# Layer 0 of a two-layer token mixer: scores over 128 and 64 channels with the mask joined to the row maximum, class experts between the dense pairs, both feed-forwards unrolled

## The chip, the core and the metric

The kernel runs on one core of one Trainium2 chip. The metric is the device time of one execution in microseconds. An execution's span runs from its first to its last instruction on the engines; the execution's time is a little longer. The engines are TensorE (PE, with its weight loads shown as PEld), VectorE (DVE), ScalarE (ACT), GpSimd (POOL) and SyncE (SP, which issues most of the loads and stores).

## The reference

There are 32 images of 128 tokens with 192 channels. Four stages each add to `h`:

```
h = tok(x)                       # depthwise convolution over 7 tokens, 192x192 product, layer norm, relu
h = h + attn0(layernorm(h))      # 12 heads over all 192 channels, causal
h = h + ffn0(layernorm(h))       # 192 -> 768 -> 192 with gelu; the first 6 tokens go to pairs of 5 experts
h = h + attn1(layernorm(h))      # 12 heads of 16 channels
h = h + ffn1(layernorm(h))       # 192 -> 768 -> 192 with gelu
```

The change touches `attn0` and the two feed-forwards. In `attn0` the queries and the keys are the same tensor, scaled per head:

```
xn = layernorm(x) * ln_w
Q = xn[:, None] * W_qk[None, :, None, :]              # 12 heads, 192 channels each
attn = softmax(where(causal, Q @ Q.T / sqrt(192), -inf))
out = (attn @ (xn - avg_wte)) * N_reg;  out = out.reshape(..., 12 * 192) @ W_o.T
```

In `ffn0` token i of the six class tokens takes two paths `gelu(tok @ A1[a] + b) @ A2[c] + b2` with a softmax gate that keeps the larger of the two; the other 122 tokens take the dense path.

## The kernel before, in words

The program is four phases, one after the other, with a barrier between them: `mixing_phase` (tok and attn0 together), `feed_forward_phase` for layer 0, `attention_phase`, and `feed_forward_phase` for layer 1. Each engine has its own hand-written order inside a phase, and semaphores tie them together. `h` stays in SBUF as 128 tokens by 32 images by 192 channels.

**Mixing.** One step per image, written out in Python, 32 of them. Work on three images runs in one step: the scores of image k, the convolution and first layer norm of image k+2, the transposes of image k+1, the attention product of image k-1. The order in step k is:

- PE (L560 to L640): `scores(k)`, `transpose_probs(k-1)`, `pointwise(k+2)`, `transpose_xn(k+1)`, `value_products(k)`, `attend(k-1)`. The scores are held as three banks of four heads (128 by 512 each). A bank gets three products in a row: the mask by an identity (L595), then two halves of 96 channels in fp32 (L598). An fp32 product shows as two records in the trace, an fp32r product as one.
- DVE (`step` of the vector block, L370 on): `add_to_h(k-2)` (L367), then three times a piece of the convolution (L305) and one `row_max` (L356: one maximum over a bank, four heads at once), then `take_xs` (L346), `ln1_a` (L310 to L314), `scale_0` (L350), `ln1_b` (L318, L321), `ln2_a` (L327 to L331), `ln2_b` (L336), `inverse_sum` (L361, L363) and `low_part` (L341). The convolution pieces stop after step 25, when the last image has been convolved.
- POOL: two accumulating loads of the vocabulary table (L241, in the first 24 steps), `rstd_1` (L245), `scale_1` (L253), `rstd_2` (L249), `normalise` (L258).
- ACT: the exponentials of a bank (L498, four heads, each an activation and a read of its sum), the copies out of PSUM (L486, L492, L505), `relu` (L478), `high_part` (L482).

`xn` is held as an fp32r high part (ACT) and an fp32r low part (DVE). `xt` is the transposed `xn`, 96 channels by 2 by 128 tokens; `ys` is `xt` times the squared head weights, the first 96 channels scaled on DVE, the others on POOL. `row_max` gives the negated maximum that ACT takes as the bias of the exponential.

**Feed-forward.** 16 pairs of images. Step u on PE is `transpose_x(u+2)`, `hidden(u+1)` into three banks, `project(u)`; DVE, ACT and POOL hold the norms, gelu, splits and sums around it. Steps 0 and 1 and the last four stand in Python, the ten between in a hardware loop (`Fori`, two steps per turn) on PE, DVE, ACT and POOL. In layer 0 all work of the class tokens stands at one place, after the loop and ahead of step 12 (`BREAK`): transposes (L1182), logits (L1195), `class_experts` with 60 hidden products (L1211) into the three hidden banks and then the second products (L1219, L1224). DVE takes the logits and the gates there (`class_gates`) and the results (`class_results`); PE waits for `res_ready` before it projects step 12.

## Time and profile before

| what | value |
|---|---|
| three runs | 1137.36, 1139.64, 1140.38 us; median 1139.64 us |
| the profiled execution | 1140.29 us |
| its span | 1138.5 us, mean granted TensorE clock 0.964 |
| busy in the span | PE 1057.2 us (93%), DVE 848.1 (74%), ACT 597.2 (52%), POOL 387.7 (34%) |
| mixing | 0 to about 622 us |
| feed-forward, layer 0 | about 622 to 804 us |
| attention, layer 1 | about 804 to 1004 us |
| feed-forward, layer 1 | about 1004 to 1138.5 us |

The profiled execution lies 0.65 us above the median. A busy share is a mean over stages with different limits, so the table says which engine works most and not what a change of one stage is worth. The timeline of one step shows who waits for whom. In these rows the start of a record matters more than its length: records of one engine overlap, so the spacing of two starts is what an instruction costs its engine.

### The profile page before, as it was taken

Reading aid. Unit: us, or ns where it says so; the run is one execution under the profiler, and the core shown is the slowest. Engines: PE = TensorE matmul, PEld = TensorE weight load, DVE = VectorE, ACT = ScalarE, POOL = GpSimd, SP = SyncE. Lnnn points to the kernel's source line nnn. Section 1 sums busy time; section 2 is a strip of 40 time slices with the busy share of each in tenths; the row PEclk is TensorE's granted clock in tenths of the full one; section 3 lists DMA queues with packets and bytes.
Section 4 is the critical chain, followed back from the end, with each engine's and each line's share of the span. In section 5 each row is a group of like instructions: output and inputs, shape, how many; then the busy total and the mean of one; then the engine's idle time right before and its main releaser. Section 6 shows DMA issues by size and latency. Waiting matters only on the chain. (4 is left out here: it accounts for less than half of the span.)

```text
span 1138.5 us, 21380 instructions
## 1 busy us (share of the span) xinstructions
PE 1057.2 (93%) x8036; PEld 893.7 (78%) x8036; DVE 848.1 (74%) x1610; ACT 597.2 (52%) x1762; POOL 387.7 (34%) x280
## 2 busy tenths in 40 slices
PE   2799999999999999999995799999699999969998
PEld 1467778778777787777864799989588888869998
DVE  7878778887888878876788899805477777558884
ACT  1564655646546455465552555624256676546554
POOL 2546555555565554543534222200200022011110
PEclk9899999999999999999999799859799999989999
DMA  9953544535445354000000900000200000000001
GB/s 213 221 112 60 108 84 83 111 62 105 89 79 111 70 97 84 1 1 1 1 1 3 236 1 0 0 1 5 64 3 2 3 3 3 2 1 29 28 21 35
DMA packets 25026, 60.73 MB, mean 53 GB/s; under 512 B 3190, under 2 KB 16107, under 8 KB 24556
## 3 DMA queue, kind: packets, MB, share of 16 engines
q0 software_dynamic: 7056, 38.54, 17.6%
q1 hardware_dynamic: 17884, 21.02, 7.6%
q8 instruction: 57, 0.93, 0.3%
q14 instruction: 29, 0.24, 0.1%
HBM read 56.11 MB, written 3.15 MB: 52 GB/s over the span
## 5 line engine op out<-in xcount | busy, mean ns | idle before, releaser
L498 ACT ACTIVATE probs<-s_ps,nmax 128x128 f32<-128x128 f32 x384 | 134.4, 372 | 141.0 <-DVE nmax L356 141.0
L598 PE MATMUL s_ps<-ys,xt 96*128 96x512 f32 x384 | 183.5, 600 | 0.0
L619 PE MATMUL ring<-w,xs 128*128 128x512 f32 (+1 forms) x640 | 165.1, 380 | 1.5 <-ACT probs_t L492 1.5
L619 PEld LDWEIGHTS ring<-w,xs 128*128 128x128 f32 x640 | 115.7, 192 | 25.3 <-ACT probs_t L492 1.7
L625 PE MATMUL o_ps<-g,probs_t 128*128 128x192 f32 x768 | 130.2, 326 | 1.0 <-ACT probs_t L492 1.0
L1076 ACT ACTIVATE gf_f<-hid_ps_f,b 128x256 f32<-128x256 f32 x192 | 79.4, 464 | 94.0 <-PE hid_ps_f L1155 91.0
L1153 PE MATMUL hid_ps_f<-xs_f,w 128*128 128x256 f32 x768 | 122.1, 291 | 6.2 <-DVE xs_f L924 6.2
L598 PEld LDWEIGHTS s_ps<-ys,xt 96*128 96x128 f32 x384 | 73.9, 192 | 67.1 <-issue 63.0
L625 PEld LDWEIGHTS o_ps<-g,probs_t 128*128 128x128 f32 x768 | 124.3, 190 | 1.2 <-issue 1.2
L245 POOL TENSOR_TENSOR rstd<-mv,nhalf 128x1 f32<-128x1 f32 x32 | 61.1, 1910 | 183.4 <-DVE mv L314 183.4
L1153 PEld LDWEIGHTS hid_ps_f<-xs_f,w 128*128 128x128 f32 x768 | 108.6, 197 | 6.8 <-issue 3.7
L258 POOL TENSOR_TENSOR probs<-probs,rinv 128x1536 f32<-128x1536 f32 x32 | 88.1, 2752 | 51.2 <-DVE rinv L363 51.1
L505 ACT ACTIVATE g<-ring 128x512 f32<-128x512 f32 (+1 forms) x160 | 84.9, 551 | 24.5 <-PE ring L620 20.8
L863 POOL TENSOR_TENSOR rstd_f<-mv_f,nhalf 128x2 f32<-128x2 f32 x32 | 29.1, 910 | 193.6 <-DVE mv_f L907 193.6
L253 POOL TENSOR_TENSOR ys<-xt,wqk 96x1536 f32<-96x1536 f32 x32 | 90.9, 2842 | 9.8 <-ACT xt L486 9.8
L341 DVE SCALAR_TENSOR_TENSOR xn<-hc,rstd,xn 128x192 fp32r<-128x192 f32 x32 | 88.6, 2770 | 3.5
L930 DVE TENSOR_TENSOR gl_f<-gf_f,gh_f 128x512 fp32r<-128x512 f32 x96 | 73.7, 792 | 21.0 <-ACT gh_f L1081 18.1
L1449 ACT ACTIVATE probs_t_a<-bank_a 128x384 f32<-128x384 f32 x128 | 55.6, 490 | 62.4 <-PE bank_a L1510 62.3
L498 ACT ACTIVATION_READ_ACCUMULATOR probs<-s_ps,nmax 128x1 f32 x384 | 81.2, 212 | 0.0
L1375 DVE TENSOR_REDUCE nmax_a<-bank_a 128x3 f32<-128x384 f32 x128 | 62.5, 551 | 20.3 <-PE bank_a L1495 20.3
L305 DVE SCALAR_TENSOR_TENSOR conv<-x_pad,taps,conv 96x512 f32<-96x512 f32 (+1 forms) x108 | 73.7, 699 | 4.4 <-ACT conv L512 4.4
L321 DVE SCALAR_TENSOR_TENSOR ypre<-ytmp,rstd,ln_b 128x192 f32<-128x192 f32 x32 | 74.4, 2326 | 1.1
(190 smaller groups left out, 2163.7 us busy)
## 6 DMA issues: line engine op xcount, KB each, us to landing
wte_acc<-in_wte POOLq DMA_DIRECT2D x49, 768.0 KB, 9.7
cls_a<-in_a SPq DMA_DIRECT2D x10, 576.0 KB, 12.7
out<-h SPq DMA_DIRECT2D x16, 192.0 KB, 2.0
x_pad<-in_x SPq DMA_DIRECT2D x2, 1152.0 KB, 26.5
raw<-in_ffn_w SPq DMA_DIRECT2D x4, 384.0 KB, 7.8
g<-in_w_o SPq DMA_DIRECT2D x1, 1152.0 KB, 9.0
g<-in_w_o SPq DMA_DIRECT2D x2, 576.0 KB, 12.3
probs<-in_w_o SPq DMA_DIRECT2D x1, 1152.0 KB, 17.4
```

The source lines that it names most:

```text
L253: nc.gpsimd.tensor_tensor(ys[:, 1], xt[q][:, 1, None, :].to_broadcast([DC, H, L]), wqk[:, 1, :, None].to_broadcast([DC, H, L]), ALU.mult). ...
L258: nc.gpsimd.tensor_tensor(probs[:, q], probs[:, q], rinv[:, q, :, None].to_broadcast([L, H, L]), ALU.mult).then_inc(probs_ready, 1)
L305: nc.vector.scalar_tensor_tensor(dst, x_pad[:, c, first:last, t:t + L], taps[:, c, t:t + 1], dst, ALU.mult, ALU.add).then_inc(conv_step, 1)
L321: nc.vector.scalar_tensor_tensor(ypre[:], ytmp[:], rstd1[:, q:q + 1], ln_b[:], ALU.mult, ALU.add).then_inc(ypre_ready, 1)
L341: nc.vector.scalar_tensor_tensor(xn[q][:, D:2 * D], hc[:, q], rstd2[:, q:q + 1], f32(xn[q][:, 0:D]), ALU.mult, ALU.subtract).then_inc(xn_l ...
L498: ins = nc.scalar.activation(probs[:, q, i, :], s_ps[:, j, L * (i % HG):L * (i % HG) + L], ACT.Exp, bias=nmax[:, q, i:i + 1], accum_out=rs ...
L505: nc.scalar.activation(g[q][:, lo:hi], ring[G_BANK[j]][:, 0:hi - lo], ACT.Copy).then_inc(bank_free[G_BANK[j]], 1)
L598: ins = nc.tensor.matmul(s_ps[:, j, :], xt[q][:, c, :], ys[:, c, HG * j:HG * j + HG, :].rearrange("p h l -> p (h l)"), start=False, stop=( ...
L619: nc.tensor.matmul(ring[b][:, 0:hi - lo], stack[i], w5[:, i, lo:hi], start=(i == 0), stop=False)
L625: ins = nc.tensor.matmul(o_ps[:, 0:D], probs_t[:, j, :], g[q][:, D * j:D * j + D], start=(j == 0), stop=(j == H - 1))
L1076: ins = nc.scalar.activation(gf[:, c, :], hid_ps[i][:, T2 * (c % 2):T2 * (c % 2) + T2], ACT.Gelu, bias=b1[:, c:c + 1])
L1153: nc.tensor.matmul(bank[:, at:at + T2], w1[:, s, cols], xs[q][:, s % 3, :], start=(s == 0), stop=False)
```

## The change

The scores now run over 128 channels and then over the other 64. `xn` gets two more blocks of columns, which hold channels 128 to 191 twice, in high and low parts, so that the transposes put these 64 channels on partitions 0 to 63 and again on 64 to 127. ACT and DVE each issue one more instruction per image for that. `ys` is 128 partitions by 12 heads (DVE); `ys_half` is 128 partitions by 8 heads (POOL): four heads on each half, and four more, of which the lower half is used. PE issues three products over 128 channels and then three over 64 channels, on the lower, the upper and the lower half of the partitions. The mask is not a product any more: `row_max` adds it to each head and takes the minimum in one instruction (the head weights are negated, so the scores are negative and the mask is +1e30), writes the masked scores back to PSUM, and ACT takes the exponential with scale -1.

```
@@ mixing_phase, DVE
             def row_max(k, q, j):
                 dve.wait_ge(s_ready, 3 * k + j + 1)
-                nc.vector.tensor_reduce(nmax[:, q, HG * j:HG * j + HG], s_ps[:, j, :].rearrange("p (h l) -> p h l", l=L),
-                                        AX.X, ALU.max, negate=True).then_inc(nmax_ready, 1)
+                for i in range(HG):
+                    head = s_ps[:, j, L * i:L * i + L]
+                    ins = nc.vector.tensor_tensor_reduce(head, head, mask[:], 1.0, 3e38, ALU.add, ALU.min,
+                                                         nmax[:, q, HG * j + i:HG * j + i + 1])
+                ins.then_inc(nmax_ready, 1)
             def low_part(k, q):
-                dve.wait_ge(xn_hi, k + 1)
+                dve.wait_ge(xn_hi, 2 * k + 2)
...
+                nc.vector.scalar_tensor_tensor(twice(xn[q], 1), hc[:, q, None, L:D].to_broadcast([L, 2, 64]),
+                                               rstd2[:, q:q + 1], f32(twice(xn[q], 0)), ALU.mult,
+                                               ALU.subtract).then_inc(xn_lo, 1)
@@ POOL
             def scale_1(k, q):
-                nc.gpsimd.tensor_tensor(ys[:, 1], xt[q][:, 1, None, :].to_broadcast([DC, H, L]),
-                                        wqk[:, 1, :, None].to_broadcast([DC, H, L]), ALU.mult).then_inc(ys1_ready, 1)
+                nc.gpsimd.tensor_tensor(ys_half[:], xt[q][:, 1, None, :].to_broadcast([L, 2 * HG, L]),
+                                        wqk[:, 1, 0:2 * HG, None].to_broadcast([L, 2 * HG, L]),
+                                        ALU.mult).then_inc(ys1_ready, 1)
@@ ACT, step
-                exps(k, q, 0)
-                exps(k, q, 1)
                 if back1:
                     take_probs_t(k - 1)
+                exps(k, q, 0)
                 if ahead1:
                     take_xt(k + 1, 1 - q)
-                exps(k, q, 2)
+                exps(k, q, 1)
                 for j in range(5):
                     take_g(k, q, j)
+                    if j == 1:
+                        exps(k, q, 2)
@@ PE, scores
                 for j in range(3):
                     if k > 0:
                         pe.wait_ge(exp_ready, 3 * k - 2 + j)
-                    nc.tensor.matmul(s_ps[:, j, :], identr[:], maskr[:, None, :].to_broadcast([L, HG, L]),
-                                     start=True, stop=False)
-                    for c in range(2):
...
+                    nc.tensor.matmul(s_ps[:, j, :], xt[q][:, 0, :],
+                                     ys[:, HG * j:HG * j + HG, :].rearrange("p h l -> p (h l)"), start=True, stop=False)
+                for j, (at, lo) in enumerate(((0, 0), (64, 0), (0, HG))):
+                    nc.tensor.matmul(s_ps[:, j, :], xt[q][at:at + 64, 1, :],
+                                     ys_half[at:at + 64, lo:lo + HG, :].rearrange("p h l -> p (h l)"), start=False,
+                                     stop=True).then_inc(s_ready, 1)
```

SP issues eleven instead of seven small loads first, because the second half of the head weights comes in four pieces. In the feed-forwards every `Fori` over pairs becomes a Python loop (SP's loop that stores the output stays). In layer 0 the class block at step 12 is gone. Its transposes stand after `project(1)`, its logits after `project(2)`, one half of an expert's hidden product ahead of and one behind `project(u)` in steps 3 to 7, the three-way second product (`class_low`) after `project(8)` and the other one (`class_high`) after `project(9)`. All of these go through the one bank `cls_ps`; the second products no longer use `out_ps`. SP loads the small tensors and the five first expert matrices ahead of the five second ones.

```
@@ feed_forward_phase, PE
             def step(u, q, ahead2, ahead1):
...
                 if ahead1:
                     hidden(u + 1, 1 - q)
-                if isinstance(u, int) and u == BREAK and first:
-                    pe.wait_ge(res_ready, 1)
+                unit = 2 * (u - UNIT0)
+                if first and 0 <= unit < 2 * NEXP:
+                    class_hidden(unit)
                 project(u, q)
+                if first and u == UNIT0 - 2:
+                    transpose_classes()
+                if first and u == UNIT0 - 1:
+                    class_logits()
+                if first and 0 <= unit < 2 * NEXP:
+                    class_hidden(unit + 1)
+                if first and u == LOW_AT:
+                    class_low()
+                if first and u == HIGH_AT:
+                    class_high()
@@ ACT
+            def class_gelu(i):
+                e, half = i // 2, i % 2
+                n = 2 * B if e < Q else R
+                act.wait_ge(c_hid_in_bank, i + 1)
...
             def step(u, q, ahead3, ahead1):
+                unit = 2 * (u - UNIT0)
+                units = first and 0 <= unit < 2 * NEXP
+                if first and 0 <= unit - 2 < 2 * NEXP:
+                    class_gelu(unit - 1)
@@ DVE
-            with dve.Fori(0, (BREAK - 2) // 2) as it:
...
+            for u in range(2, NPAIR):
+                step(u, u % 2, u + 4 < NPAIR, u + 3 < NPAIR, u + 2 < NPAIR, u + 1 < NPAIR, True)
+                if first and u == UNIT0 - 1:
+                    dve.wait_ge(xt_in_bank, 1)
+                    nc.vector.tensor_copy(xt[:].rearrange("p c t r -> p (c t r)"), xt_ps).then_inc(xt_ready, 1)
+                    class_logits()
+                if first and u == UNIT0:
+                    class_shift()
+                if first and u == UNIT0 + 2:
+                    class_gates()
+                if first and u == LOW_AT:
+                    class_low()
+                if first and u == HIGH_AT:
+                    class_high()
```

Three places show how the order moves. The first is DVE in a mixing step, from the end of one image's low part to the first row maximum of the next. Before:

```order
L341 SCALAR_TENSOR_TENSOR xn<-hc,rstd,xn 128x192
L367 TENSOR_TENSOR h<-o_ps,h 128x192
L305 SCALAR_TENSOR_TENSOR conv<-x_pad,taps,conv 96x512
L356 TENSOR_REDUCE nmax<-s_ps 128x4
L305 SCALAR_TENSOR_TENSOR conv<-x_pad,taps,conv 96x512
```

And in the changed kernel, where the instruction that reads and writes the scores and the read of its result are named ISA:

```order
L351 SCALAR_TENSOR_TENSOR xn<-hc,rstd,xn 128x192
L353 SCALAR_TENSOR_TENSOR xn<-hc,rstd,xn 128x128
L383 TENSOR_TENSOR h<-o_ps,h 128x192
L315 SCALAR_TENSOR_TENSOR conv<-x_pad,taps,conv 96x512
L371 ISA s_ps,nmax<-s_ps,mask 128x128
L371 ISA nmax 128x1
```

One reduction of a bank has become four such pairs, so an image has twelve pairs where it had three reductions, and there is one more low part per image.

The second place is PE's scores in the same step, up to the transposes of the probabilities. Before:

```order
L595 MATMUL s_ps<-maskr,identr 128x512
L598 MATMUL s_ps<-ys,xt 128x512 x2
L595 MATMUL s_ps<-maskr,identr 128x512
L598 MATMUL s_ps<-ys,xt 128x512 x2
L595 MATMUL s_ps<-maskr,identr 128x512
L598 MATMUL s_ps<-ys,xt 128x512 x2
L608 MATMUL ring<-ident,probs 128x128 x12
```

And now:

```order
L614 MATMUL s_ps<-ys,xt 128x512 x3
L617 MATMUL s_ps<-ys_half,xt 128x512 x3
L626 MATMUL ring<-ident,probs 128x128 x12
```

The three mask products are gone, and the second half of every bank's sum has moved behind the first half of all three.

The third place is PE at the class tokens of layer 0. Before, between the loop and step 12:

```order
L1182 MATMUL cls_ps_f<-ident,c_xf_f 96x96 x4
L1195 MATMUL cls_ps_f<-cls_gw,xt_f 96x12 x4
L1211 MATMUL hid_ps_f<-xt_f,cls_a 128x64 x36
L1211 MATMUL hid_ps_f<-xt_f,cls_a 128x96 x24
L1219 MATMUL out_ps_f<-cls_a,hid_q_f 96x192 x6
L1224 MATMUL cls_ps_f<-cls_a,hid_t_f 32x192 x18
```

And now, around the projection of step 3 (six products are one half of an expert):

```order
L1255 MATMUL cls_ps_f<-xt_f,cls_a 128x64 x6
L1207 MATMUL out_ps_f<-w,gh_f 128x384 x12
L1213 MATMUL out_ps_f<-w,gl_f 128x192 x12
L1255 MATMUL cls_ps_f<-xt_f,cls_a 128x64 x6
L1181 MATMUL x_ps_f<-identr,xn_f 128x128 x6
```

The block of 60 hidden products has become ten groups of six, two in each of steps 3 to 7, with dense work ahead of and behind each.

## Rows read from the trace of the kernel before

**Rows 1.** Windows: stretch, its length, busy us (instructions) by engine, granted clock, DMA
```profile
74.10:585.20 511.10, 511.08 (x2520) 393.71 (x2520) 402.00 (x588) 277.75 (x1023) 269.69 (x158) 1.00 0.35 67
622.00:731.10 109.10, 99.06 (x762) 98.16 (x763) 98.72 (x225) 66.08 (x137) 32.01 (x32) 0.93 0.27 62
731.10:775.50 44.40, 42.56 (x230) 38.02 (x229) 4.99 (x22) 10.31 (x33) 0.21 (x1) 0.65 0.00 1
...
733.30:758.90 25.60, 25.59 (x120) 25.35 (x120) 2.83 (x19) 9.51 (x30) 0.00 (x0) 0.50 0.00 1
```

**Rows 2.** Timeline, PE, one mixing step: start us, us, engine, line, operation
```profile
287.73 0.80 PE L595 MATMUL s_ps<-maskr,identr 128*128 128x512 f32 x1
...
289.68 0.79 PE L595 MATMUL s_ps<-maskr,identr 128*128 128x512 f32 x1
...
295.84 1.10 PE L619 MATMUL ring<-w,xs 128*128 128x512 f32 x4
...
297.00 1.10 PE L619 MATMUL ring<-w,xs 128*128 128x512 f32 x4
```

**Rows 3.** Timeline, DVE, the same mixing step and the start of the next
```profile
288.84 0.34 DVE L367 TENSOR_TENSOR h<-o_ps,h 128x192 f32<-128x192 f32 x1
289.10 0.73 DVE L305 SCALAR_TENSOR_TENSOR conv<-x_pad,taps,conv 96x512 f32<-96x512 f32 x1
289.76 0.68 DVE L356 TENSOR_REDUCE nmax<-s_ps 128x4 f32<-128x512 f32 x1
290.36 0.73 DVE L305 SCALAR_TENSOR_TENSOR conv<-x_pad,taps,conv 96x512 f32<-96x512 f32 x1
...
294.47 0.56 DVE L346 CAST xs<-ring 128x384 fp32r<-128x384 f32 x1 [1.51 <-PE ring L575]
...
295.60 0.15 DVE L314 TENSOR_SCALAR mv<-mv 128x1 f32<-128x1 f32 x1
295.67 1.75 DVE L350 TENSOR_TENSOR ys<-xt,wqk 96x1536 f32<-96x1536 f32 x1
...
298.33 2.46 DVE L321 SCALAR_TENSOR_TENSOR ypre<-ytmp,rstd,ln_b 128x192 f32<-128x192 f32 x1
...
303.63 2.93 DVE L341 SCALAR_TENSOR_TENSOR xn<-hc,rstd,xn 128x192 fp32r<-128x192 f32 x1
306.49 0.35 DVE L367 TENSOR_TENSOR h<-o_ps,h 128x192 f32<-128x192 f32 x1
```

**Rows 4.** Timeline, POOL's scaling of the second 96 channels in that step
```profile
297.82 2.75 POOL L253 TENSOR_TENSOR ys<-xt,wqk 96x1536 f32<-96x1536 f32 x1
```

**Rows 5.** Timeline, ACT, two exponentials and a read of the sum between
```profile
290.83 0.36 ACT L498 ACTIVATE probs<-s_ps,nmax 128x128 f32<-128x128 f32 x1
291.08 0.20 ACT L498 ACTIVATION_READ_ACCUMULATOR probs<-s_ps,nmax 128x1 f32 x1
291.17 0.36 ACT L498 ACTIVATE probs<-s_ps,nmax 128x128 f32<-128x128 f32 x1
```

**Rows 6.** Timeline, PE, the second products of the class experts
```profile
763.94 4.82 PE L1224 MATMUL cls_ps_f<-cls_a,hid_t_f 128*32 128x192 f32 x36
768.69 2.19 PE L1219 MATMUL out_ps_f<-cls_a,hid_q_f 128*96 128x192 f32 x12
770.81 4.80 PE L1224 MATMUL cls_ps_f<-cls_a,hid_t_f 128*32 128x192 f32 x36
775.54 0.70 PE L1141 MATMUL x_ps_f<-identr,xn_f 128*128 128x128 f32 x6
```

**Rows 7.** Timeline, layer 0 at step 2: PE's next transposes, DVE's class norm
```profile
655.86 0.70 PE L1141 MATMUL x_ps_f<-identr,xn_f 128*128 128x128 f32 x6
...
657.80 0.66 DVE L958 TENSOR_SCALAR c_xf_f<-cls_tok,c_mv_f,c_rstd_f 96x192 f32<-96x192 f32 x2
```

**Rows 8.** Timeline, PE in attention: products on groups of 32 partitions
```profile
901.81 0.95 PE L1495 MATMUL bank_a<-kt_a,qt_a 32*128 32x128 f32 x24
902.58 0.90 PE L1510 MATMUL bank_a<-qm_a,kt_a 32*128 32x128 f32 x24
```

More of the change, by code:

```diff
@@ L889, in _ @@
                 add_b2(4)
-            with pool.Fori(0, (NPAIR - 6) // 2) as it:
-                for q in range(2):
-                    rstd_of(it * 2 + (6 + q), q)
-                    if first:
-                        add_b2(it * 2 + (5 + q))
+            for u in range(6, NPAIR):
+                rstd_of(u, u % 2)
+                if first:
+                    add_b2(u - 1)
             if first:
@@ L1123, in _ @@
             step(1, 1, True, True)
-            with act.Fori(0, (BREAK - 2) // 2) as it:
-                for q in range(2):
-                    step(it * 2 + (2 + q), q, True, True)
-            if first:
-                act.wait_ge(cls_in, 16 * (2 * NEXP + 7))
-                class_experts()
-            for u in range(BREAK, NPAIR):
+            for u in range(2, NPAIR):
                 step(u, u % 2, u + 3 < NPAIR, u + 1 < NPAIR)
@@ L1248, in _ @@
             step(1, 1, True, True)
[L1249 to L1256 removed]
+            for u in range(2, NPAIR):
                 step(u, u % 2, u + 2 < NPAIR, u + 1 < NPAIR)
```

222 lines of the change are left out of this document (117 added, 105 removed).

## Prediction

> **What bounds the kernel now.** I read the windows by stage first [rows 1]. In the 511.1 us of the mixing's steady steps PE is busy for 511.08 us, at full clock: there PE sets the time. Layer 0's feed-forward is close to that (99 of 109 us, with its start in it). Then comes a hole: from 731.10 to 775.50 us, 44.4 us at a mean clock of 0.65, PE works on the class tokens alone and does no dense pair. So two places can give time, and each has another limit behind it.
>
> For the mixing I then read one step engine by engine. The steady stretch holds 29 steps, 17.6 us each. In PE's timeline [rows 2] a bank of scores comes every 1.95 us (287.73 to 289.68). Five fp32r products of 512 columns take 1.16 us (295.84 to 297.00), 0.23 us each; so a bank is 0.23 us for the mask and four records of 0.43 us for the two fp32 products. In DVE's timeline [rows 3] the step is 17.65 us too (288.84 to 306.49), and only one idle time belongs to PE: 1.51 us ahead of the copy at 294.47. Without it that copy would start 0.60 us after the last reduction started, as 0.60 lies between 289.76 and 290.36; so the wait costs 1.59 us of spacing. **DVE is only 1.59 us from being the bound itself.** The reader should see this in the rows: everything else in DVE's step is work, or waits for POOL that are part of DVE's own chain. The two long records are such waits: the addition at 298.33 takes 2.46 us while POOL's scaling [rows 4] runs, and the low part at 303.63 takes 2.93 us, ending as late as that because POOL is normalising. Additions of that width take 0.34 us elsewhere [rows 3].
>
> **The change part by part: mixing, PE.** The three mask products go: 3 x 0.23 = 0.70 us. The products over 64 channels are three instead of three over 96, but the first two lie on different halves of the partitions. If those run side by side, 2 records of 0.43 us go, 0.86 us; if not, nothing goes. The trace has the nearest case in attention [rows 8]: 24 records on four groups of 32 partitions take 0.77 us, 0.032 each, though one of 128 columns, in proportion to the 512-column record of 0.43 us, would take 0.107. So I take the 0.86. I give 0.2 us back for changing the shape of the array twice. PE alone would then need 17.65 - 0.70 - 0.86 + 0.2 = 16.29 us a step (17.15 without the overlap).
>
> **Mixing, DVE.** Its chain without the idle time is 17.65 - 1.59 = 16.06 us. Three reductions at 0.60 go: -1.80. The extra low part is narrower than the addition that takes 0.26 us from start to start (288.84 to 289.10): +0.26. POOL's scaling runs over 8 instead of 12 head blocks, 2.75 us becoming 1.83 in proportion and a little more with a fixed part; the addition behind it is released some 0.80 earlier: -0.80. That leaves 13.72 us plus twelve pairs of the new instruction and its read. **The pair is the unknown price.** No row shows it. The main instruction reads PSUM and a tensor in SBUF like the addition at 288.84, 192 columns in 0.26 us; for 128 columns that is between 0.17 (in proportion) and 0.26 (no saving). A read of a result costs ACT 0.09 us from start to start (291.08 to 291.17) [rows 5], and DVE's own small operations start 0.07 us apart (295.60 to 295.67). So a pair costs 0.24 to 0.35 us. I take the middle, 0.29, since neither end is nearer to it. Twelve pairs are then 3.48 us and DVE's step is 17.20 us: DVE becomes the bound, and the step gains 0.45 us instead of PE's 1.36. At 0.24 it is 16.60, at 0.35 it is 17.92.
>
> The extra high part on ACT is a copy of the kind that takes 0.36 us [rows 5]; ACT is busy 277.75 of 511 us, so it is covered, and the low part behind it waits for POOL's normalising anyway. If POOL were faster, that 0.36 us would show. ACT's new order lets it empty the transposed probabilities first; with DVE as the bound nobody waits for that. PE will now stand idle about a microsecond a step, ahead of the third value product, because its bank is freed by DVE's late copy.
>
> The sum: 24 of the 29 steady steps hold convolution pieces, 24 x 0.45 = 10.8 us gained. In the last five they are gone (DVE is then two microseconds below PE), so PE stays the bound: 5 x about 1.3 = 6.5 us gained. Two opening steps and the last row maxima, where DVE already sets the pace, lose 3 x (3.48 - 1.80 - 0.80 + 0.26) = 3.4 us. The four more loads ahead of the large ones on SP's queue are small; I count nothing for them, as the large ones are needed only after the first images' norms. **Mixing: -13.9 us.**
>
> **Layer 0's feed-forward.** The 44.4 us go. In their place PE gets, between dense products: the transposes and the logits, at most the 2.2 us that lie ahead of the hidden products now; the hidden products, 25.6 us at clock 0.50 [rows 1], so 12.8 us at full clock with dense work around them; the second product of the wide kind, 12 records in 2.12 us (768.69 to 770.81), twice, 4.2 us; and the three-way one. That took 4.75 and 4.73 us for 36 records [rows 6], 9.5 us. Its new order goes round the three groups of columns in turn; at 0.177 us a record alone and three at a time 72 records are 4.2 us, and I take 4.8, since the groups of 32 in rows 8 come within a tenth of such an ideal. New waits: PE's transposes of the class tokens stand ahead of the transposes at 655.86, and DVE's class norm ends at 657.80 + 0.66 = 658.46 [rows 7]: 2.6 us. A step later PE's logits wait until DVE is through its last low part and has copied the transposed classes; I put 0.8 us on that (0 to 2.7). Behind DVE's waits for the logits stand its additions to `h`, needed only after the next transposes and hidden products, 4 us later. In steps 3 to 7 PE's step grows by 2.6 us, and DVE's gates and ACT's gelu fit into that. Sum: 2.2 + 12.8 + 4.2 + 4.8 + 2.6 + 0.8 = 27.4. **-17.0 us**, with bounds of -23 (no new wait) and -11 (three-way product as before, all waits).
>
> The loops that become straight code gain nothing that I can see: PE has no gap in a pair. All together 1140.3 - 13.9 - 17.0 = 1109.4 us against the profiled execution, which is 0.65 us above the median: 1109 us.
>
> **A rule against it.** In rows 3 DVE's next instruction starts before the last one has ended (the copy at 294.47 lasts 0.56, and operations behind small ones follow after 0.07 while these last 0.15). The Trainium skill, in "VectorE: DVE Perf Modes", section "The DRAIN you can't avoid", says that the next operation does not start until the pipeline is empty, and its rules for authors ask for fewer operations. By that rule four pairs in place of one reduction lose; the rows speak against it for plain operations, but none of them reads an accumulator. It is the second rival below.
>
> **The rivals.** (a) *The mixing gives nothing.* A pair costs 0.32 to 0.385 us, and what PE gains DVE spends. For it: 13.72 + 12 x 0.33 = 17.68, the old step. Against it: that is the upper part of the bounds. At 0.35 the 24 steps lose 6.5 us, the five gain 6.5, the rest loses 5.6, and with layer 0's 17.0 the time is 1129. The same time comes out if PE's clock falls at one of the new waits: the class block ran for about 31 us (2 x 0.35 x 44.4) at half clock behind less than a microsecond of waiting. (b) *The pair does not overlap*, and the kernel is slower. The place is DVE's row maximum; the read of the result waits until the main instruction has ended. Then a pair is 0.28 (the 0.34 us addition, scaled by half of the way) plus a read of 0.15, 0.43 us; the step is 18.88, 24 steps lose 29.5, the rest loses 8.5, and against 6.5 and 17.0 gained the time is 1155. It decides from 0.385 us a pair, where all sums to zero. For it: a maximum over a row is only known at the end of the row. Against it: ACT does the same with its sum, and its next exponential starts 0.34 us after the last [rows 5], less than the exponential itself lasts. (c) *PE stays the bound*: a pair of 0.22 us or less, or POOL holding DVE up less than now. Then 29 steps gain 1.36, and the time is about 1085. Against it: 0.22 is less than the bare addition at 0.26.
>
> **How the numbers follow.** Forecast (pair 0.24 to 0.32 us, DVE the bound): chance 0.58, 1093 to 1120 us. Rival (a): 0.17, 1120 to 1140, of which 0.03 is within 0.3%. Rival (b): 0.13, of which 0.01 is within 0.3%. Rival (c): 0.12, about 1085. A measurement of this kernel can tell about 0.3% (3.4 us) from no change. Faster is 0.58 + 0.14 + 0.12 = 0.84, the same 0.04, slower 0.12. The range of 1092 to 1141 leaves out rival (c) but for its upper edge and most of rival (b).
>
> **What would show it.** In the profile after: the new pair at about 0.29 us from start to start; DVE without idle time behind its last row maximum, and a short idle time of PE in each step instead; steady steps of 17.2 us, and of 16.3 in the last five; banks' second products of 64 channels with the second starting beside the first; no stretch of layer 0 without dense pairs, ten groups of class products of 1.3 us, and a wait of 2 to 3 us on PE behind the second projection. A pair above 0.385 us would make the forecast wrong in sign, one below 0.22 in size.

## The result and the profile after

The changed kernel takes 1091.63 us (median of 4 runs, 1089.72 to 1094.46) where the kernel before took 1138.81 on the same chip: ratio 0.9588, 95% interval 0.9561 to 0.9614. That is 47.2 us less. The forecast was 30.6 less (1109), with a range that ended at 1092, so the time lies just below it. The profiled execution took 1092.50 us, its span is 1090.7.

The starts of DVE's first scaling (one per image) and of PE's transposes cut both traces at the same places:

| stretch | before, us | after, us | difference | forecast |
|---|---|---|---|---|
| start to the third image's scaling | 64.56 | 69.86 | +5.3 | +2.3 |
| 24 steps with convolution | 425.24 | 397.30 | -27.9 | -10.8 |
| five steps without | 86.99 | 80.74 | -6.3 | -6.5 |
| from there to layer 0's first transposes | 50.14 | 50.32 | +0.2 | +1.1 |
| layer 0, first to last transposes | 156.17 | 136.82 | -19.3 | -17.0 |
| attention and layer 1, to its last transposes | 331.91 | 332.21 | +0.3 | 0 |

Windows of the changed kernel, columns as in [rows 1]: the 24 steps, the five, and layer 0's steps with hidden halves of the class experts.

```profile
69.86:467.16 397.30, 397.30 (x2018) 300.78 (x2017) 342.26 (x1034) 231.56 (x875) 208.93 (x139) 1.00 0.46 88
467.16:547.90 80.74, 80.74 (x413) 61.55 (x412) 62.09 (x199) 44.78 (x173) 35.05 (x20) 1.00 0.00 1
...
642.71:693.00 50.29, 50.29 (x418) 50.29 (x417) 32.91 (x88) 32.86 (x83) 9.90 (x10) 1.00 0.00 1
```

PE is busy without a gap in all three, at full clock. The ends of PE's records are modelled, so a short wait of PE can hide in such a row; which engine sets the pace of a mixing step is settled by the experiments below. In the third, class products run at a granted clock of 1.00, where [rows 1] had 0.50 for the same products in a block of their own.

One steady step. PE's timeline, the scores (in place of [rows 2]):

```profile
307.78 2.74 PE L614 MATMUL s_ps<-ys,xt 128*128 128x512 f32 x6
310.45 1.98 PE L617 MATMUL s_ps<-ys_half,xt 64*128 64x512 f32 x6
312.36 1.53 PE L626 MATMUL ring<-ident,probs 128*128 128x128 f32 x12
```

The scores take 2.67 us over 128 channels and 1.91 over 64, 4.58 together; three banks of 1.95 were 5.85. That is 1.27 us less. The first two products over 64 channels do run side by side. Two lines of the same step, cut by the narrow windows 309.9 to 311.5 and 310.9 to 310.98, hold two records of 128 channels in a row and the first two of 64:

```profile
309.50 1.02 PE L614 MATMUL s_ps<-ys,xt 128*128 128x512 f32 x2
```

```profile
310.45 0.70 PE L617 MATMUL s_ps<-ys_half,xt 64*128 64x512 f32 x2
```

DVE's timeline of the same step (in place of [rows 3]), from one scaling to the next:

```profile
301.44 1.75 DVE L363 TENSOR_TENSOR ys<-xt,wqk 128x1536 f32<-128x1536 f32 x1
...
304.10 1.59 DVE L331 SCALAR_TENSOR_TENSOR ypre<-ytmp,rstd,ln_b 128x192 f32<-128x192 f32 x1
...
308.83 2.64 DVE L351 SCALAR_TENSOR_TENSOR xn<-hc,rstd,xn 128x192 fp32r<-128x192 f32 x1 [0.41 <-ACT xn L499]
311.40 0.34 DVE L353 SCALAR_TENSOR_TENSOR xn<-hc,rstd,xn 128x128 fp32r<-128x128 f32 x1
...
312.58 0.28 DVE L371 CUSTOM_DVE_ANT_0 s_ps<-s_ps,mask 128x128 f32<-128x128 f32 x1
312.80 0.13 DVE L371 DVE_READ_ACCUMULATOR2_ANT nmax<- 128x1 f32 x1
312.80 0.32 DVE L371 CUSTOM_DVE_ANT_0 s_ps<-s_ps,mask 128x128 f32<-128x128 f32 x1
...
313.54 0.74 DVE L315 SCALAR_TENSOR_TENSOR conv<-x_pad,taps,conv 96x512 f32<-96x512 f32 x1
...
316.78 0.54 DVE L359 CAST xs<-ring 128x384 fp32r<-128x384 f32 x1
...
317.97 1.75 DVE L363 TENSOR_TENSOR ys<-xt,wqk 128x1536 f32<-128x1536 f32 x1
```

The reader should see four things. The step is 16.53 us. Four pairs take 0.96 us (312.58 to 313.54), 0.24 each; the read of one result and the next main instruction start at the same time. The copy of `xs` at 316.78 follows at once, where it waited 1.51 us before. And the addition at 304.10 is 0.87 us shorter than its 2.46 in [rows 3], because POOL's scaling, the answer to [rows 4], is shorter:

```profile
303.59 1.89 POOL L262 TENSOR_TENSOR ys_half<-xt,wqk 128x1024 f32<-128x1024 f32 x1
```

DVE's waits over the 24 steps: all belong to its own chain through POOL and ACT, none to PE.

```profile
DVE hc L346 <- POOL rstd L258: 15.9, 24, 0.7
DVE ytmp L328 <- POOL rstd L254: 11.0, 24, 0.5
DVE stats L337 <- ACT h L494: 10.3, 24, 0.4
DVE xn L351 <- ACT xn L499: 9.8, 24, 0.4
```

Layer 0, PE's timeline (in place of [rows 6, 7]): class transposes, logits, the first hidden half, the three-way product and the wide one.

```profile
628.97 0.54 PE L1222 MATMUL cls_ps_f<-ident,c_xf_f 96*96 96x96 f32 x4 [2.77 <-DVE c_xf_f L982]
...
637.86 0.85 PE L1236 MATMUL cls_ps_f<-cls_gw,xt_f 96*96 96x12 f32 x8 [0.84 <-DVE xt_f L1088]
...
642.71 1.45 PE L1255 MATMUL cls_ps_f<-xt_f,cls_a 96*128 96x64 f32 x12
643.97 2.33 PE L1207 MATMUL out_ps_f<-w,gh_f 128*128 128x384 f32 x12
...
697.03 4.10 PE L1266 MATMUL cls_ps_f<-cls_a,hid_t_f 128*32 128x192 f32 x72
701.07 0.70 PE L1181 MATMUL x_ps_f<-identr,xn_f 128*128 128x128 f32 x6
...
708.62 4.06 PE L1275 MATMUL cls_ps_f<-cls_a,hid_q_f 128*96 128x192 f32 x24
712.39 0.76 PE L1181 MATMUL x_ps_f<-identr,xn_f 128*128 128x128 f32 x6
```

The two forecast waits are there, 2.77 and 0.84 us. A hidden half takes 1.26 us, the three-way product 4.04 for 72 records and the wide one 3.77 for 24.

The opening lost time. SP's queue issues the loads of `w_o` later than before; first before, then after:

```profile
7.39 1.71 SPq L228 DMA_DIRECT2D g<-in_w_o  x3
9.15 0.59 SPq L228 DMA_DIRECT2D probs<-in_w_o  x1
```

```profile
5.43 2.47 SPq L229 DMA_DIRECT2D wqk<-in_w_qk  x4
...
10.04 1.70 SPq L237 DMA_DIRECT2D g<-in_w_o  x3
11.78 1.24 SPq L237 DMA_DIRECT2D probs<-in_w_o  x1
```

In this execution the last of them lands 21.7 us after its issue (17.4 before), so near 33.5 us where it was 26.6. ACT splits `w` from it and DVE waits for ACT, in DVE's timeline after:

```profile
35.69 2.56 DVE L444 TENSOR_TENSOR w<-g,w 128x2304 fp32r<-128x2304 f32 x1 [5.56 <-ACT w L566]
```

### The profile page after: what moved, and what is told of

It reads as the page before. It is cut to its first block and busy times, and to the rows that moved or that the text cites. A ratio compares the mean times of both kernels' runs of the same rounds, so it can differ in the third digit from the quotient of the medians.

```text
span 1090.7 us, 21455 instructions
## 1 busy us (share of the span) xinstructions
PE 1003.3 (92%) x7940; PEld 844.7 (77%) x7940; DVE 847.3 (78%) x2313; ACT 596.9 (55%) x1794; POOL 358.8 (33%) x280
## 5 line engine op out<-in xcount | busy, mean ns | idle before, releaser
L516 ACT ACTIVATE probs<-s_ps,nmax 128x128 f32<-128x128 f32 x384 | 140.9, 430 | 7.9 <-DVE nmax L371 7.9
L510 ACT ACTIVATE probs_t<-ring 128x512 f32<-128x512 f32 x96 | 50.6, 598 | 147.2 <-PE ring L626 147.2
L254 POOL TENSOR_TENSOR rstd<-mv,nhalf 128x1 f32<-128x1 f32 x32 | 55.4, 1732 | 172.6 <-DVE mv L324 172.6
L516 ACT ACTIVATION_READ_ACCUMULATOR probs<-s_ps,nmax 128x1 f32 x384 | 103.7, 270 | 0.0
L371 DVE CUSTOM_DVE_ANT_0 s_ps<-s_ps,mask 128x128 f32<-128x128 f32 x384 | 98.6, 316 | 5.4 <-PE s_ps L617 5.4
L954 DVE TENSOR_TENSOR gl_f<-gf_f,gh_f 128x512 fp32r<-128x512 f32 x96 | 70.6, 746 | 33.6 <-ACT gh_f L1117 31.6
L614 PE MATMUL s_ps<-ys,xt 128*128 128x512 f32 x192 | 89.6, 604 | 3.6 <-POOL ys_half L262 2.7
L351 DVE SCALAR_TENSOR_TENSOR xn<-hc,rstd,xn 128x192 fp32r<-128x192 f32 x32 | 79.9, 2497 | 12.3 <-ACT xn L499 12.3
L524 ACT ACTIVATE g<-ring 128x512 f32<-128x512 f32 (+1 forms) x160 | 87.9, 617 | 0.5 <-PE ring L638 0.5
L1207 PE MATMUL out_ps_f<-w,gh_f 128*128 128x384 f32 x384 | 72.8, 337 | 3.0 <-DVE h L963 3.0
## 6 DMA issues: line engine op xcount, KB each, us to landing
g<-in_w_o SPq DMA_DIRECT2D x2, 576.0 KB, 14.4
probs<-in_w_o SPq DMA_DIRECT2D x1, 1152.0 KB, 21.7
```

Source lines behind the costliest of these rows:

```text
L351: nc.vector.scalar_tensor_tensor(xn[q][:, D:2 * D], hc[:, q], rstd2[:, q:q + 1], f32(xn[q][:, 0:D]), ALU.mult, ALU.subtract).then_inc(xn_l ...
L371: ins = nc.vector.tensor_tensor_reduce(head, head, mask[:], 1.0, 3e38, ALU.add, ALU.min, nmax[:, q, HG * j + i:HG * j + i + 1])
L516: ins = nc.scalar.activation(probs[:, q, i, :], s_ps[:, j, L * (i % HG):L * (i % HG) + L], ACT.Exp, bias=nmax[:, q, i:i + 1], scale=-1.0, ...
L524: nc.scalar.activation(g[q][:, lo:hi], ring[G_BANK[j]][:, 0:hi - lo], ACT.Copy).then_inc(bank_free[G_BANK[j]], 1)
L614: nc.tensor.matmul(s_ps[:, j, :], xt[q][:, 0, :], ys[:, HG * j:HG * j + HG, :].rearrange("p h l -> p (h l)"), start=True, stop=False)
L1207: nc.tensor.matmul(out_ps[:, i, 0:2 * D], gh[q][:, c, t], w2[:, c].rearrange("f s d -> f (s d)"), start=(c == 0), stop=False, skip_group_c ...
```

## The experiments

The theory from the two traces: in the mixing DVE became the bound, as forecast, but with pairs of 0.24 us, which leaves DVE and PE almost level; layer 0's block is spread and keeps the clock; the opening loses to SP's queue.

**The two parts apart.** Two kernels join one part of the change with the other part as before. `mix_only` is the changed kernel with this function of the kernel before, `ffn_only` the kernel before with it from the changed one:

```
def feed_forward_phase(nc, io, keep, layer):
    ...
```

> The mixing of the changed kernel with the feed-forwards of the kernel before. Theory: the two parts add up, and the mixing's part is what the traces show between the first score and layer 0's first transposes: 24 steps of 16.54 us for 17.65, five of 16.46 for 17.59, and about 5 us lost in the opening, 28.7 us in all. So 1138.8 - 28.7 = 1110 us (1107 to 1113), with steps of 16.54 us. Rival: a piece of the gain needs the other part (straight code, or PE's clock carried into layer 0); then this kernel and the one with the other part alone together gain less than 47 us by more than 4 us.

> The feed-forwards of the changed kernel with the mixing of the kernel before. Theory: layer 0 gains 19.3 us as in the two traces (156.17 us from its first transposes to its last before, 136.82 after), layer 1 nothing: 1138.8 - 19.3 = 1119.5 us (1117 to 1122). Rival, the forecast's terms: 17.0 us, 1121.8; rival, the straight code is worth something in layer 1 too: under 1117.

Measured: 1106.89 us (ratio 0.9724, 0.9708 to 0.9740) and 1123.32 (0.9862, 0.9846 to 0.9877), against 1138.52. The gains are 31.6 and 15.2 us, together 46.8 of 47.2: the parts add up and the rival falls. The expected gains were 28.7 and 19.3, and both times lie just outside their ranges (1107 to 1113 and 1117 to 1122); the traces say why for the most part. In the first the steps are 16.54 us as expected, but DVE's product on `w` waits 2.61 us instead of 5.56. In the second layer 0 takes 139.46 us and not 136.82, and 1123.32 is nearer to the 1121.8 of the forecast's terms than to 1119.5. The same 32 products behind the class transposes, in windows of this kernel and of the changed one:

```profile
659.13:664.74 5.61, 5.61 (x32) 5.61 (x32) 2.89 (x9) 2.42 (x6) 0.00 (x0) 0.60 0.00 0
```

```profile
629.81:633.42 3.61, 3.61 (x32) 3.61 (x32) 2.28 (x7) 2.12 (x5) 0.00 (x0) 1.00 0.00 0
```

Behind the same wait of 2.77 us the mean granted clock is 0.60 in the one, half clock (1.2 GHz) for most of the stretch, and 1.00 in the other (2.4 GHz), and that costs 2 us. The 156.17 us of layer 0 before is also the longest of three traces with the block: `mix_only` has 153.7, `unrolled_only` 153.9. So the 19.3 us come from two single traces, one long before and one short after; the times give 15.2.

**The loops alone.**

```diff
-            with pe.Fori(0, (BREAK - 2) // 2) as it:
+            for it in range((BREAK - 2) // 2):
```

This is done on PE, DVE, ACT and POOL of the kernel before.

> The kernel before with its feed-forward loops written out, and nothing else. Theory: PE has no gap in a dense pair before, so the time is that of the kernel before, 1138.8 within 2, and the class block stays at 44.4 us, the most of it at half clock. Rival: the loops cost something at their ends or hold an engine back ahead of the class block; then layer 0 is shorter by 2 us or more.

Measured: 1138.48 us, ratio 0.9996 (0.9986 to 1.0005). The straight code gains nothing by itself; it only lets class work stand between chosen steps. Layer 0's step with the class block is 50.45 us in this trace and 51.93 in that of before, where `mix_only`, with the loops, has 50.34.

**Which engine bounds the steady step.** DVE gets four more pairs per image:

```diff
                 ins.then_inc(nmax_ready, 1)
+                if j == 2:
+                    dve.wait_ge(nmax_ready, 3 * k + 1)
+                    for i in range(HG):
+                        nc.vector.tensor_tensor_reduce(spare[:, i, :], mask[:], mask[:], 1.0, 3e38,
+                                                       ALU.add, ALU.min, spare_min[:, i:i + 1])
```

> The changed kernel with four more pairs of DVE (on the mask alone, into spare tensors) behind each image's last row maximum. Theory: in the 24 steps with convolution DVE is the bound, PE only 0.08 us behind it; a pair costs 0.245 us, so DVE's step grows by 0.98 us to 17.5 and the 24 steps by 23.5 us, and PE shows idle time in each step; in the five steps without convolution DVE has two microseconds to spare and nothing is lost; 2 to 3 us more around them: 1091.6 + 26 = 1117 (1113 to 1121). Rival: PE is the bound and DVE has slack that the trace hides; then the step grows by less than 0.5 us and the time stays under 1104.

Measured: 1113.32 us (1112.55 to 1113.95). The steps with convolution are 17.38 us, 0.84 longer, and the five without it still take 80.75 us. DVE's timeline, from the first added pair to the copy behind the last:

```profile
309.37 0.28 DVE L379 CUSTOM_DVE_ANT_0 spare<-mask 128x128 f32<-128x128 f32 x1
309.58 0.07 DVE L379 DVE_READ_ACCUMULATOR2_ANT spare_min<- 128x1 f32 x1
...
310.21 0.55 DVE L361 CAST xs<-ring 128x384 fp32r<-128x384 f32 x1
```

and PE's timeline, the first value product behind that copy:

```profile
310.81 1.19 PE L644 MATMUL ring<-w,xs 128*128 128x512 f32 x4 [0.63 <-DVE xs L361]
```

Four pairs on SBUF take 0.84 us (309.37 to 310.21), and the step grows by exactly that. PE, which showed no gap, now waits for DVE's copy. So in the steps with convolution DVE is the bound; that a pair on SBUF is 0.21 and not 0.245 makes 24 x 0.14 = 3.4 us of the 3.7 by which the time is under the expected 1117.

**What a pair is made of, and where PE's own bound lies.**

```diff
+                if j == 2:
+                    ins = nc.vector.tensor_reduce(nmax[:, q, HG * j:HG * j + HG],
+                                                  s_ps[:, j, :].rearrange("p (h l) -> p h l", l=L), AX.X, ALU.min)
+                else:
...
+                        if j == 0:
                             ins = nc.vector.tensor_tensor_reduce(head, head, mask[:], 1.0, 3e38, ALU.add, ALU.min,
                                                                  nmax[:, q, HG * j + i:HG * j + i + 1])
+                        else:
+                            ins = nc.vector.tensor_tensor(head, head, mask[:], ALU.add)
```

> The changed kernel with three forms of DVE's row maximum: the first bank with the pairs as now, the second with a plain addition of the mask and no maximum, the third with one reduction over the four heads and no mask. It leaves out the causal mask of four heads and the row maxima of four others. Theory: the read of the result costs no time of its own, because it runs beside the next main instruction, so the four plain additions start 0.25 us apart like the four pairs; the reduction costs 0.60 as before, so DVE's step falls by about 0.4 us and PE becomes the bound at 16.46 us a step: the span falls by about 2 us and DVE shows idle time ahead of its copy of xs. Rival: the additions start 0.17 us apart (128 columns in proportion to 192 in 0.26), and each read costs 0.08; then DVE's step falls by about 0.7. A second rival on the bound: PE's records hide waits, and the step falls under 16.3.

DVE's timeline of one step:

```profile
373.83 0.30 DVE L376 CUSTOM_DVE_ANT_0 s_ps<-s_ps,mask 128x128 f32<-128x128 f32 x1 [0.35 <-PE s_ps L625]
...
374.05 0.33 DVE L376 CUSTOM_DVE_ANT_0 s_ps<-s_ps,mask 128x128 f32<-128x128 f32 x1
...
374.79 0.74 DVE L315 SCALAR_TENSOR_TENSOR conv<-x_pad,taps,conv 96x512 f32<-96x512 f32 x1
375.45 0.88 DVE L379 TENSOR_TENSOR s_ps<-s_ps,mask 128x128 f32<-128x128 f32 x4
376.25 0.74 DVE L315 SCALAR_TENSOR_TENSOR conv<-x_pad,taps,conv 96x512 f32<-96x512 f32 x1
376.90 0.68 DVE L370 TENSOR_REDUCE nmax<-s_ps 128x4 f32<-128x512 f32 x1
377.50 0.54 DVE L359 CAST xs<-ring 128x384 fp32r<-128x384 f32 x1
```

Four plain additions take 0.80 us (375.45 to 376.25), 0.20 each; the reduction takes 0.60 as before. So a pair is an addition plus 0.04: neither the theory (0.25, the read free) nor the rival (0.17 and 0.08) had it right; it lies between. On the bound: three early steps of this trace are 16.01 us, the later ones 16.46. DVE alone runs at 16.01 until it has caught up with PE; then it waits for PE's scores in every step (0.35 us at 373.83) and PE holds it at 16.46. So PE's own step is 16.46 us, and in the changed kernel DVE stands 0.08 above it. PE shows that as work and not as idle time: its value products take 5.36 us a step in the changed kernel and 5.29 here, means of ten steps. The time of the one execution is 1088.0.

**The overlap of the products over 64 channels.**

```diff
-                    nc.tensor.matmul(s_ps[:, j, :], xt[q][at:at + 64, 1, :],
-                                     ys_half[at:at + 64, lo:lo + HG, :]...
+                    nc.tensor.matmul(s_ps[:, j, :], xt[q][:, 1, :],
+                                     ys_half[:, lo:lo + HG, :]...
```

> The changed kernel with the three products over 64 channels run over all 128 rows, so that no two of them can lie side by side (the scores then hold other products). Theory: the six records then take 6 x 0.445 = 2.67 us where they take 1.91 now, so the overlap is worth 0.76 us a step; PE becomes the bound at 16.46 + 0.76 = 17.2 us, 29 steps lose 0.7 us, the span grows by 20 us to 1111. Rival: the half products take less time for another reason (64 rows in place of 96 or 128), with little or no overlap; then the six records stay near 1.9 us or between, and the span grows by less than 10 us.

PE's timeline of one step:

```profile
313.61 2.74 PE L614 MATMUL s_ps<-ys,xt 128*128 128x512 f32 x6
316.19 2.74 PE L617 MATMUL s_ps<-ys_half,xt 128*128 128x512 f32 x6
318.76 1.47 PE L626 MATMUL ring<-ident,probs 128*128 128x128 f32 x12
```

The six records take 2.57 us (316.19 to 318.76) in place of 1.91, so these six are 0.66 us cheaper over 64 rows; PE is the bound at 16.99 us a step, 0.53 above 16.46. The one execution took 1106.93 us; the span grows by 14.4 us, not 20. The overlap is real (the line at 310.45 above shows two records side by side), and the trace shows where the rest of the 0.66 goes. Without a change of shape the six records of 128 channels ahead take 2.58 us (313.61 to 316.19) where they took 2.67, and the transposes of the probabilities behind take 1.31 where they took 1.37. So the whole is worth 0.66 - 0.09 - 0.06 = 0.51 us.

**The opening.** First the four small loads moved behind those of `w_o`:

```diff
             sp.dma_start(wqk[:, 0, :], io["w_qk"][0:L]).then_inc(first_in, 16)
-            for at, heads in HALF_HEADS:
-                for i, lo in enumerate(heads):
-                    sp.dma_start(wqk[at:at + 64, 1, HG * i:HG * i + HG],
-                                 io["w_qk"][L:D, lo:lo + HG]).then_inc(first_in, 16)
...
                     sp.dma_start(raw[i][at:at + hi - lo], wo_v[lo:hi]).then_inc(w_in, 16)
+            for at, heads in HALF_HEADS:
+                for i, lo in enumerate(heads):
+                    sp.dma_start(wqk[at:at + 64, 1, HG * i:HG * i + HG],
+                                 io["w_qk"][L:D, lo:lo + HG]).then_inc(half_in, 16)
```

On DVE the squares of `wqk` move behind the first low part and wait there for `half_in`.

> The changed kernel with the four loads of half rows of w_qk moved behind the four loads of w_o on SP's queue, under a semaphore of their own, and the squares of w_qk computed after the first low part. Theory: the opening lost 5 to 6 us because these four hold SP's queue for 2.47 us ahead of the w_o loads, which then land about 7 us later (33.5 for 26.5 us) and let ACT and DVE wait; with them behind, the wait of DVE ahead of its product on w goes, the second scaling starts near 48 us for 53.6, and the time is 1086.5 (1084 to 1089). Rival: the w_o loads land late for another reason (other transfers, or the reading of w_o itself); then the wait stays and the time is 1091.6 within 2.

Measured: 1094.73 us (1092.33 to 1098.46; ratio 0.9615, 0.9594 to 0.9636), no gain: a miss. The last load of `w_o` was issued at 9.23 and landed 16.2 us later, near 25.4, and DVE's wait ahead of its product on `w` went to 0.18, as the theory says. But the small loads now queued behind it, and DVE waited for them instead:

```profile
26.61 0.18 DVE L433 TENSOR_TENSOR wqk<-wqk 128x20 f32<-128x20 f32 x1 [5.79 <-DMA wqk<-in_w_qk]
```

So from another engine's queue, at the head of ACT's program:

```diff
-                    sp.dma_start(wqk[at:at + 64, 1, HG * i:HG * i + HG],
+                    act.dma_start(wqk[at:at + 64, 1, HG * i:HG * i + HG],
```

> The changed kernel with the four loads of half rows of w_qk issued by ACT, which is idle until 5.2 us, and not by SP. Theory: what costs the opening is the 2.47 us that they hold SP's queue ahead of the loads of w_o; from ACT they are early as well and hold nobody, so w_o lands near 27 us, DVE's product on w starts near 31 us for 32.2 to 35.9, and the second scaling near 48.5 us for 50.7 to 53.8: 4 us less, 1087.5 (1085.5 to 1089.5). Rival: the small rows themselves delay the other transfers, whichever queue issues them; then w_o lands late as before and the time stays at 1091.6 within 2.

Measured: 1088.45 us (1086.67 to 1090.23; ratio 0.9568, 0.9550 to 0.9587). DVE's product on `w` starts at 30.96 behind a wait of 0.72, the second scaling is at 48.86. But the changed kernel itself, on the same chip, showed no wait there in its profile:

> The changed kernel itself, for the comparison with the three others on one chip. Theory: 1091.6 (1089 to 1094), the spread made by the opening (DVE's product on w waits 2 to 6 us for w_o, as the loads happen to land) and by the clock behind PE's wait for the class norm (layer 0 at 136.8 or 139.5 us). Rival: the spread lies elsewhere; then opening and layer 0 repeat within 0.5 us while the times differ by more.

Measured: 1089.85 us (1088.86 to 1093.66; ratio 0.9588, 0.9567 to 0.9608), with 24 steps in 397.09 us as always. In this execution the last load of `w_o` landed 13.9 us after its issue at 11.76, near 25.7, the product on `w` started at 30.32 with 0.18 of waiting, the second scaling at 48.23. Layer 0 took 138.99. So the loads of `w_o` land 14 to 22 us after the issue from one execution to the next, and a landing up to some 28 us costs nothing. The four small loads take 2.6 us of that margin. How long the wait is differs from one execution to the next, but that there is one is the rule: of the eight traces with the four loads ahead of `w_o` on SP's queue, seven show DVE's wait ahead of the product on `w`, 2.03 to 5.74 us, and only this one shows 0.18. The six traces in which they are not there show 0.18 five times and 0.72 once. So the wait comes with the place of the four loads. In the times, the gain of issuing them from ACT alone is not resolved, as the two intervals overlap.

**Layer 0's two waits.** First the class transposes alone, ahead of the next projection:

```diff
+                if first and u == UNIT0 - 1:
+                    transpose_classes()
                 project(u, q)
-                if first and u == UNIT0 - 2:
-                    transpose_classes()
```

> The changed kernel with the class tokens' transposes on PE ahead of the second dense projection and not behind the first. Theory: PE's 2.8 us of waiting for DVE's class norm ahead of these transposes is the one avoidable wait of layer 0, and PE reaches the new place after the norm has ended; nothing else comes later, so 1091.6 - 2.8 = 1088.8 (1087.5 to 1090.5). Rival: the wait moves, because DVE's copy of the transposed classes and with it the logits come later; then PE waits 2 to 3 us longer ahead of the logits, and the time stays at 1091.6.

Measured: 1089.53 us (ratio 0.9562, 0.9549 to 0.9576). The 2.77 us went, but PE waits 2.04 us ahead of the logits for DVE's copy of the transposed classes, and the three steps concerned take 8.31 + 10.87 + 11.63 = 30.81 us where they took 11.31 + 9.28 + 10.17 = 30.76. The rival was right on the wait:

```profile
636.28 0.85 PE L1236 MATMUL cls_ps_f<-cls_gw,xt_f 96*96 96x12 f32 x8 [2.04 <-DVE xt_f L1088]
```

The time lies in the theory's range (1087.5 to 1090.5), but its interval overlaps that of the changed kernel, and the three steps gained nothing. Then everything a step later, and DVE's copy at the start of its step, not at the end:

```diff
-        UNIT0 = 3
+        UNIT0 = 4
...
+                if first and u == UNIT0 - 2:
+                    transpose_classes()
                 project(u, q)
-                if first and u == UNIT0 - 2:
-                    transpose_classes()
```

On DVE the copy of `xt` moves from the end of step 2 to behind `add_to_h(2)` in step 3.

> The changed kernel with the class experts one step later: the transposes on PE ahead of the second step's projection, DVE's copy of them at the start of its third step, the logits behind the third projection and the hidden halves in steps 4 to 8. Theory: the two waits of PE, 2.77 us for DVE's class norm and 0.84 for DVE's copy, are what layer 0 still loses, and both go because each producer now has a step's time; layer 0's first to last transposes take 133.2 us for 136.8, and PE's clock cannot fall behind these waits (the traces with 139 to 139.7 us show it fallen there). So 1091.6 - 3.6 = 1088.0 (1086 to 1089.5). Rival: the wait moves on, to DVE's eight copies of the logits ahead of the first hidden half, or to the class results at the end; then layer 0 stays within 1 us of 136.8 and the time at 1091.6 within 2.

Measured: 1086.52 us (1083.56 to 1086.81; ratio 0.9542, 0.9525 to 0.9560). PE waits for no class operand any more; the steps are 8.30, 7.93 and 8.13 us, then 10.2, and layer 0 takes 132.66 us. This gain is resolved: the interval ends below that of the changed kernel on the same chip (0.9567 to 0.9608).

**Both mends.**

> The changed kernel with both: the loads of half rows from ACT and the class experts one step later. Theory: the two places lie 600 us apart and add, 1091.6 - 4 - 3.6 = 1084 (1081 to 1087). Rival: one of them only moves its wait; then 1087 to 1089.

Measured: 1084.30 us (1083.95 to 1085.72; ratio 0.9531, 0.9517 to 0.9546), the shortest time of all kernels here and 5.5 us under the changed kernel on the same chip. Whether it gains on `later_class` is not resolved; the intervals overlap. The second scaling is at 48.22, layer 0 takes 133.70 us, and the five runs lie within 1.8 us of each other, those of the changed kernel within 4.8.

## Why the prediction missed

**The mixing: the mechanism held, one price was too high.** The step that failed is "a pair costs 0.24 to 0.35 us. I take the middle, 0.29". It is 0.24: the lower bound. The bounds were built from 0.17 to 0.26 for the main instruction and, on top, 0.07 to 0.09 for the read. The additions of `three_forms` show 0.20 for the first, and the read, which starts together with the next main instruction, adds 0.04. Twelve pairs are 2.88 us and not 3.48, and DVE's step 16.54 and not 17.20. Over 24 steps 0.66 us is 15.8 of the 17.1 us by which this stretch was under-forecast (12 x 0.05 = 0.60 of it the pairs); most of the rest are two longer steps of before, 19.12 and 17.82 us, counted at 17.65. The other terms stood: POOL's shorter scaling gave 0.87 for 0.80, the second low part cost 0.26 (311.40 to 311.66), and DVE's chain without pairs is 16.54 - 2.88 = 13.66 us for 13.72. ACT's extra copy shows as a wait of 0.41 us ahead of the low part, but the low part still ends with POOL's normalising: from DVE's `hc` to the end of the low part's turn are 3.80 us (307.60 to 311.40), as before (302.69 to 306.49).

**The choice of the middle was the fault.** The rows of before decided nothing between the bounds, as none reads an accumulator on DVE, and the forecast needed one price. At 0.24 the prediction itself gave a step of 16.60, and its own sum gives 1092.6 us, where 1091.63 was measured. That this is so near is partly luck: against the forecast the opening was 3.0 us worse, while layer 0 and what follows the last scaling were 2.3 and 0.9 us better in the two traces.

**PE's step** is 16.46 us for 16.29. The overlap itself gave what was forecast, two records of 0.43 us. Two terms were too low. The 0.2 us "for changing the shape of the array twice" had no row behind it; 0.86 - 0.2 was to be 0.66, and `whole_half` shows 0.51 to 0.53, so the changes cost 0.33 to 0.35. And the transposes of `xn` into `xt`, now on blocks of 128 columns and not 96, take 0.47 us a step for 0.36 before; the prediction counted nothing for them. In the five last steps PE is the bound, as forecast, and they gained 6.3 us for 6.5. That agreement is luck in part: four of these steps gain 1.1 us each and not 1.3 (about 16.46 for 17.59), and the rest, 1.7, lies at the ends: the first of them takes 14.88 us, as DVE, without convolution pieces, catches up with PE, and the last of before took 16.61. With DVE at 16.54 the forecast idle time of PE, near a microsecond a step, shrank to some 0.07 us.

**The four loads on SP's queue** were "small; I count nothing for them, as the large ones are needed only after the first images' norms". Here the cover was named but not measured: `w_o` landed at 26.6 before, and ACT came to it at 28.38, a margin of 1.8 us against the 2.6 that the loads take. In the profiled execution the 2.6 us on the queue and a slower transfer made a wait of 5.56; in six of seven other traces with this order the wait is 2.0 to 5.7 us.

**Layer 0** came out at 19.3 us for 17.0 in the two traces, and at 15.2 in the times of `ffn_only`. In the traces the hidden halves cost 2.66 us a step, 13.3 in five, for 12.8; the three-way product 4.2 us for 4.8 (11.68 less a plain step of 7.50) and the wide one 3.8 for 4.2; the transposes, the logits and the two waits together (11.31 - 8.37) + (9.28 - 7.66) = 4.6 us for 5.6. That is 25.9 for 27.4, and a start 0.8 us earlier that is no part of the change. The waits stood where they were forecast. The clock risk behind them, which the prediction put into rival (a), is real but small: of the eight traces with this placement two, the profiled execution among them, have the step behind the 2.8 us wait in 9.3 us, the other six in 10.3 to 11.2. So the trace after had luck there, and the clock costs 1 to 2 us where it falls.

**The rivals.** (b) fell: the pairs do overlap. The Trainium skill, "VectorE: DVE Perf Modes", section "The DRAIN you can't avoid", lets the next operation start only when the pipeline is empty, and adds, which the prediction left out, that a next operation which is not held back starts earlier. The trace agrees with the addition: a main instruction lasts 0.32 us and the next starts 0.25 after it, and the plain additions last 0.28 and start 0.20 apart. (a) fell with the price. (c), PE staying the bound at about 1085, was close in its time, since DVE ended 0.08 us a step above PE; the added pairs show that it was DVE all the same. The totals of (a) and (b), 1129 and 1155, are counted from the profiled 1140.3 and the forecast from the median, 0.65 less; nothing hangs on that.

## What to carry to other kernels

Where two engines are within a few per cent of each other, the price of an instruction that no row shows decides which of them binds: bound it by the spacing of starts of its own kind, don't simply add a read that can run beside the next instruction, and let the range reach the case in which the other engine binds. A load that is moved back on its queue is covered only by the time between its landing and its need, so read that margin, and how much landings vary, before counting nothing. And where a producer and a consumer on two engines meet in the same step, move both ends by a step; moving one only moves the wait.

## What was not expected of the hardware

- The main instruction of the added minimum and the read of its result cost 0.24 us together on PSUM and 0.21 on SBUF, 0.04 more than a plain addition on PSUM; the read starts together with the next main instruction.
- The same wait of 2.77 us of PE was followed by a mean granted clock of 0.60 over the next 32 products in one kernel's trace and of 1.00 in another's, with the same work around it.
- Two products over 64 channels on different halves of the partitions start their records together (two in 0.70 us, where two of 128 channels in a row take 1.02). Passing from 128 to 64 rows and back costs some 0.34 us a step, an estimate: the 0.86 of two records less the 0.51 to 0.53 that `whole_half` shows.
- The same load, issued at the same time (11.76 and 11.78 us), landed after 13.9 us in one execution and 21.7 in another. The Trainium skill, "DMA: Bandwidth & Descriptors", section "Issuing engines are not separate DMA queues", says that another engine's queue saves only the time to issue. The runs agree as far as they go: with the small loads on ACT's queue the last load of `w_o` was issued at 10.34 us in one trace and 9.41 in another, for 11.78, and took 18.4 and 17.6 us to land, inside the 13.9 to 21.9 of the order with all on SP.
